# Straight-line steps instead of a loop, with v and y written in place and x in three buffers

## The chip, the cores and the metric

The kernel runs on one core of one Trainium2 chip. The metric is the device time of one execution in microseconds, the median of several runs; lower is better. Engines are named as the profile names them: PE (TensorE, with PEld for its weight loads), DVE (VectorE), ACT (ScalarE), POOL (GpSimd) and SP (SyncE, which here only issues DMAs).

## What is computed

The input x has 32 images of 16 x 16 pixels and 128 channels, all in float32. The reference does three things in turn:

```
x = x + grouped_conv3x3(group_norm(x)) + bias          # 8 groups of 16 channels
t = tokens of x                                        # 256 tokens per image, 128 channels
t = t + nystrom_attention(layer_norm(t))               # see below
t = t + small_net(layer_norm(t))                       # 7 layers of 40 on features of each token
```

The attention normalizes its input a second time, makes q, k and v by one 128 x 384 product, has 8 heads of 16 and 64 landmarks (means of four tokens), and computes

```
out = softmax(q kl') @ pinv(softmax(ql kl')) @ (softmax(ql k') @ v)  +  conv33_over_tokens(v)
t   = nx * omega + out @ w_out + b_out
```

where pinv is six rounds of a matrix iteration per head, and the convolution over 33 tokens of v is called the residual below.

## The kernel before

The 32 images are taken in 16 units of two (512 tokens, a tile of 128 partitions x 4 x 128). The program has a setup, a first half, which computes conv, q, k, v, and the landmark softmaxes, and a second half, which does the matrix iteration, the attention output and the small net. This change is to the setup and the first half, and to one line of the second.

The first half is a software pipeline written out by hand. `steps` (L381) calls `run(s, ...)` for s = -3 to 15 on every engine, and step s works on four units at once: x of unit s+3 is loaded, transposed by PE (`x_by_channel`, L464) and group-normalized; unit s+2 is convolved (`conv`), transposed back (`conv_by_token`) and added to x (`add_t`, L701); unit s+1 is layer-normalized, projected to q, k and v and stored; unit s goes through the landmark softmaxes and the product with v (`attn3_v`, L571). The order of the calls in `run` is the order on each engine; engines wait for each other through semaphores that count units. Steps -3 to 1 and 12 to 15 are written out in the program, and steps 2 to 11 are five rounds of a `Fori` loop with two steps in its body, on all five engines (L388 to L394). In the loop the unit number is a register, so waits and addresses are computed from it.

Names that the change touches:

- `xs` holds x of two units (L161). SP loads unit s+3 at the top of step s (`load`, L399) when `add_t` of unit s+1 has read the buffer. `add_t(s+1)` is one of DVE's last pieces in step s-1. Units 0 and 1 are loaded in the setup.
- On SP the first half begins with `toeplitz` (L403: 24 DMAs with two waits, which build the residual's matrices) and `late_loads` (L418); only then come the steps, so the load of unit 2 (step -1) and all later ones stand behind those.
- `copy_v` (L741) adds the bias to v in PSUM with four DVE instructions and writes `v_s`, which has pairs of heads of 32 columns and a 33rd column of ones. SP then copies the 32 columns to `v_all` by DMA (L441). `attn3_v` reads `v_s`; the residual and `add_res` (L1595, second half, POOL) read `v_all`.
- `make_y` (L964) makes y on POOL into `y_s`, and SP copies it to `y_all` by DMA (L446).
- In a step SP issues, in this order: the load of x(s+3), the store of q(s+1) to DRAM (waits for `copy_q`), the copies of v and y, the store of a(s) to DRAM (waits for POOL's `norm_attn2`).

Of the kernel before, what the change touches and what calls it, by code (L numbers as in the profile page):

```python
# [17 lines left out]
P = 128  # L18
# [14 lines left out]
FRONT = 3  # L33
SG = LM + D
# [55 lines left out]
def build(nc, x, conv_w, conv_b, ln_g, ln_b, w_qkv, w_out, b_out, res_k, omega, ffn_w, ffn_b, out):  # L90
# [13 lines left out]
    with ctx:  # L104
# [14 lines left out]
        v_all = sb("v_all", [P, NU * UT, C])  # L119
# [41 lines left out]
        xs = sb("xs", [P, 2, UT, C], actx)  # L161
# [7 lines left out]
        v_s = sb("v_s", [P, 2, UT, PAIRS, VS], actx)  # L169
        y_s = sb("y_s", [P, 2, UT, C], actx)  # L170
# [34 lines left out]
        s_x = sems("x_loaded", 2)  # L205
# [7 lines left out]
        def load_x(eng, u, par):  # L213
            eng.dma_start(xs[:, par, :, :], x_v[bass.ds(u, 1)].rearrange("u p t c -> p (u t) c")).then_inc(s_x[par], 16)

        with nc.Block() as block:
            @block.sync
            def _(eng):
                load_x(eng, 0, 0)
# [6 lines left out]
            def _(eng):  # L226
# [30 lines left out]
                eng.memset(v_s[:, :, :, :, 2 * D:VS], 1.0).then_inc(s_made, 1)  # L257
# [69 lines left out]
        s_y = sem("y_stored")  # L327
# [12 lines left out]
        s_vst = sems("v_stored", 2)  # L340
        s_yst = sems("y_stored_by_unit", 2)
# [27 lines left out]
        v_by_image = v_all[:, :, :].rearrange("p (i b) c -> p i b c", b=2)  # L369
# [1287 lines left out]
```

## Time and profile before

| | us |
|---|---|
| median of 3 runs | 951.51 (949.2 to 952.15) |
| the profiled execution | 955.19 |
| its span, first to last instruction | 953.5 |

| engine | busy us | share of the span |
|---|---|---|
| PE | 811.6 | 85% |
| DVE | 613.5 | 64% |
| ACT | 430.2 | 45% |
| POOL | 316.1 | 33% |

The setup ends at 12 us, the first half at about 389 us, and the rest is the second half. PE is busy most of the time and its granted clock is 0.953 of full speed as a mean over the span, so one asks where PE stands still and where its clock is low, stretch by stretch. The chain of waits that the profile follows back from the end stays on PE for the largest part of the second half; it does not reach into the first half, which therefore has to be read from the timeline, the waits and the table of stretches.

### The profile page before, as it was taken

The page shows a single profiled execution, that of the slowest core. Times are in us where ns is not written, and L with a number is a line of the kernel's source. Part 1 is how long each engine was busy: PE and PEld are TensorE (multiplying, and loading weights), DVE is VectorE, ACT ScalarE, POOL GpSimd, SP SyncE. Part 2 cuts the span into 40 slices and gives each one's busy share as a digit, 9 for nine tenths or more (in the row PEclk, how much of TensorE's full clock was granted, in tenths as well). Part 3 has the DMA queues.
Part 4 walks back from the last instruction along what each step waited for, and adds up shares of the span by engine and source line. Part 5 has one row for each costly group of instructions (what it writes and reads, how often), then busy time and mean ns, then how long its engine had stood idle before and what let it go on. Part 6 is the DMA issues. An engine that isn't in the chain of part 4 may idle for free.

```text
span 953.5 us, 34970 instructions
## 1 busy us (share of the span) xinstructions
PE 811.6 (85%) x14618; PEld 580.7 (61%) x14618; DVE 613.5 (64%) x2279; ACT 430.2 (45%) x937; POOL 316.1 (33%) x497
## 2 busy tenths in 40 slices
PE   3169888898899879799899899899999998998975
PEld 2045555555656554597767667767767768767552
DVE  3147686777777742478757666666667577487452
ACT  0024453455445451255445546545545545555433
POOL 1334454655655720200600701502403404206114
PEclk9679998999999979899999999999999999999987
DMA  4422232222322210201011010010010010010000
GB/s 136 106 56 57 58 82 74 67 55 76 89 55 69 78 57 1 67 1 47 3 29 41 3 46 25 4 46 25 2 47 25 2 46 25 2 47 3 23 2 22
DMA packets 86052, 40.54 MB, mean 43 GB/s; under 512 B 56748, under 2 KB 77740, under 8 KB 85932
## 3 DMA queue, kind: packets, MB, share of 16 engines
q1 hardware_dynamic: 85932, 38.80, 15.0%
q8 instruction: 92, 1.51, 0.7%
q14 instruction: 28, 0.23, 0.1%
HBM read 15.46 MB, written 15.21 MB: 32 GB/s over the span
## 4 chain that ended last, share of the span: by engine, by line
PE 40%; DVE 14%; POOL 2%; issue 1%; SPq 0%; ACT 0%; DVEq 0%; DMA 0%; POOLq 0%
PE psum L1163 19%; PE psum L1253 6%; PE psum L1202 4%; PE psum L1208 4%; PE psum L1219 2%; POOL o_t L1598 2%; DVE dt L1408 2%; PE psum L1249 1%; PE psum L1260 1%; DVE e L1436 1%; DVE mx L1435 1%; DVE bst L1455 1%; DVE st L1397 1%; DVE t L1452 1%; PE psum L1233 1%
## 5 line engine op out<-in xcount | busy, mean ns | idle before, releaser
L1163 PEld LDWEIGHTS psum<-dt,s2c 64*64 64x64 f32 x3072 | 114.1, 134 | 43.4 <-issue 43.3
L1163 PE MATMUL psum<-dt,s2c 64*64 64x80 f32 x3072 | 127.3, 233 | 15.0 <-DVE et L1410 15.0
L1315 ACT ACTIVATE s2c<-psum 128x256 f32<-128x256 f32 x192 | 73.8, 384 | 139.4 <-PE psum L1163 137.4
L1163 PE MATMUL psum<-st 64*64 64x80 f32 x3072 | 127.5, 235 | 2.0 <-DVE st L1426 1.4
L1163 PEld LDWEIGHTS psum<-st 64*64 64x64 f32 x3072 | 115.8, 137 | 18.0 <-issue 15.7
L1597 POOL TENSOR_TENSOR seen<-ones 128x1 f32<-128x1 f32 x16 | 3.1, 194 | 372.2 <-DVE o_t L1444 372.2
L1408 DVE SCALAR_TENSOR_TENSOR dt<-st,psum 128x256 f32<-128x256 f32 x192 | 79.2, 412 | 34.4 <-ACT s2c L1315 34.3
L1322 ACT ACTIVATE st<-psum 128x256 f32<-128x256 f32 x160 | 59.8, 384 | 54.0 <-PE psum L1163 52.3
L496 PE MATMUL psum<-pad,wconv 64*64 64x256 f32 x1152 | 78.1, 416 | 0.0
L1202 PE MATMUL psum<-klblk,b_q 128*128 128x512 f32 x128 | 68.2, 636 | 10.2 <-DVE e L1436 10.2
L891 ACT ACTIVATE e<-psum,nm 128x256 f32<-128x256 f32 x128 | 50.2, 475 | 56.6 <-DVE nm L753 56.2
L1426 DVE TENSOR_TENSOR st<-psum,et 128x64 f32<-128x64 f32 x160 | 32.9, 220 | 60.7 <-ACT st L1322 59.4
L496 PEld LDWEIGHTS psum<-pad,wconv 64*64 64x64 f32 x1152 | 44.5, 145 | 23.6 <-issue 11.5
L941 POOL TENSOR_TENSOR gr<-gve,mhalf 128x2 f32<-128x2 f32 x16 | 11.3, 709 | 128.4 <-DVE gve L693 128.4
L1606 POOL TENSOR_SCALAR xn<-t,bmv,brs 128x128 f32<-128x128 f32 x64 | 51.6, 816 | 1.5 <-issue 1.5
L1328 ACT ACTIVATE e<-e 128x512 f32<-128x512 f32 x64 | 40.1, 628 | 21.5 <-DVE e L1436 21.0
L1436 DVE TENSOR_TENSOR e<-psum,mx 128x512 f32<-128x512 f32 x64 | 44.3, 692 | 2.2
L753 DVE TENSOR_REDUCE nm<-psum 128x2 f32<-128x512 f32 x64 | 41.2, 685 | 5.6 <-PE psum L555 5.2
L1435 DVE TENSOR_REDUCE mx<-psum 128x8 f32<-128x512 f32 x64 | 43.6, 681 | 0.5 <-PE psum L1202 0.5
L468 PE MATMUL psum<-ident,xs 128*128 128x128 f32 x64 | 12.7, 332 | 35.7 <-DMA xs<-in_x 32.0
L1410 DVE TENSOR_TENSOR et<-psum,st 128x64 f32<-128x64 f32 x192 | 41.7, 217 | 0.0
L1409 DVE SCALAR_TENSOR_TENSOR dt<-st,psum 128x64 f32<-128x64 f32 x192 | 41.0, 214 | 0.0
(198 smaller groups left out, 1604.9 us busy)
## 6 DMA issues: line engine op xcount, KB each, us to landing
xs<-in_x SPq DMA_DIRECT2D x16, 256.0 KB, 3.6
q_dram<-qsb SPq DMA_DIRECT2D x16, 256.0 KB, 2.0
v_all<-v_s SPq DMA_DIRECT2D x16, 256.0 KB, 3.6
y_all<-y_s SPq DMA_DIRECT2D x16, 256.0 KB, 3.5
a_dram<-a_st SPq DMA_DIRECT2D x16, 256.0 KB, 3.4
aw<-a_dram SPq DMA_DIRECT2D x64, 64.0 KB, 2.4
b_q<-q_dram SPq DMA_DIRECT2D x16, 256.0 KB, 2.8
out<-fin SPq DMA_DIRECT2D x8, 512.0 KB, 3.3
```

Of the source, the lines that this page charges most:

```text
L496: ins = eng.matmul(ps_c[half][img * HALF_C:(img + 1) * HALF_C, 0:TOK], wconv[r, tap, r], pad[r, par, img, dy:dy + SIDE, dx:dx + SIDE], sta ...
L891: ins = eng.activation(e3[:, img, k, :], ring[b][:, img * TOK:(img + 1) * TOK], ACT.Exp, bias=nm3[:, 2 * k + img:2 * k + img + 1])
L1163: ins = eng.matmul(ps_p[q][r, i * SG:(i + 1) * SG], lhs[r, un, pr.start + i, 0:LM], rhs[r, un, pr.start + i, :], start=True, stop=True, sk ...
L1202: eng.matmul(ps_b[un][t % 2][:, :], b_q[:, un, t * P:(t + 1) * P], klblk[:, un, t // 2, :, :], start=True, stop=True).then_inc(s_sm[un], 1)
L1253: ins = eng.matmul(dst, fwm[:, n - 1, :], src[:, half, :], start=True, stop=True)
L1315: eng.activation(s2c[:, un, pr, :], src[:, :, 0:LM], ACT.Copy, scale=0.25).then_inc(s_s2, 1)
L1322: eng.activation(st[:, un, pr, 0:LM], src[:, :, 0:LM], ACT.Copy).then_inc(s_ec, 1)
L1408: eng.scalar_tensor_tensor(dt[:, un, pr, r], st[:, un, pr, r], 3.0, src[:, :, r], ALU.mult, ALU.add)
L1410: eng.tensor_tensor(et[:, un, pr, :], src[:, :, w], st[:, un, pr, w], ALU.add).then_inc(s_e, 1)
L1435: sim[un].done(eng.tensor_reduce(mx, src, AX.X, ALU.max))
L1436: eng.tensor_tensor(e1[:, un, t % 2, :].rearrange("p (h m) -> p h m", h=HEADS), src, mx.rearrange("p (h o) -> p h o", o=1).broadcast_to([P ...
L1606: eng.tensor_scalar(xn[:, un, t, :], t2[:, un, t, :], bmv[:, un, t, 0:1], brs[:, un, t:t + 1], ALU.subtract, ALU.mult)
```

## The change

All steps are written out; the loop is gone on all five engines, and with it the register arithmetic. `xs` has three buffers (XB = 3): units 0 to 2 are loaded in the setup, and unit s+3 is loaded at the top of step s when `add_t` of unit s has read its buffer. `v_all` now has the 33-column layout itself: `copy_v` is one DVE instruction that writes it, `attn3_v` reads it, and the residual and `add_res` read it with a pitch of 33 per pair of heads. `make_y` writes `y_all` directly. The two DMA copies and the waits for them are gone. The order of the calls in each engine's `run` is as before.

```
-        v_all = sb("v_all", [P, NU * UT, C])
+        v_all = sb("v_all", [P, NU * UT, PAIRS, VS])
-        xs = sb("xs", [P, 2, UT, C], actx)
+        xs = sb("xs", [P, XB, UT, C], actx)
-        v_s = sb("v_s", [P, 2, UT, PAIRS, VS], actx)
-        y_s = sb("y_s", [P, 2, UT, C], actx)
...
-                load_x(eng, 1, 1)
+                for u in range(1, XB):
+                    load_x(eng, u)
...
-                eng.memset(v_s[:, :, :, :, 2 * D:VS], 1.0).then_inc(s_made, 1)
+                eng.memset(v_all[:, :, :, 2 * D:VS], 1.0).then_inc(s_made, 1)
...
-            for s in range(-FRONT, 2):
-                at(s)
-            with eng.Fori(1, NU // 2 - 2, 1) as i:
-                for par in range(2):
-                    run(i * 2 + par, par, True, True, True, True, True)
-            for s in range(NU - 4, NU):
+            for s in range(-FRONT, NU):
                 at(s)
...
-                def load(u, par):
-                    since(eng, s_t, u, 2)
-                    load_x(eng, u, par)
+                def load(u):
+                    since(eng, s_t, u, XB)
+                    load_x(eng, u)
...
-                    if front and not (isinstance(u, int) and u + FRONT < 2):
-                        load(u + FRONT, 1 - par)
+                    if front and u + FRONT >= XB:
+                        load(u + FRONT)
                     if proj:
                         since(eng, s_qd, u + 1)
-                        eng.dma_start(q_dram[bass.ds(u + 1, 1)].rearrange("u p c -> p (u c)"), qsb[:, 1 - par, :])\
-                           .then_inc(s_qst[1 - par], 16)
-                        since(eng, s_vd, u + 1)
-                        eng.nop(nofuse=True)
-                        eng.dma_start(v_all[:, bass.ds((u + 1) * UT, UT), :].rearrange("p t (k c) -> p (t k) c", k=PAIRS),
-                                      v_s[:, 1 - par, :, :, 0:2 * D].rearrange("p t k c -> p (t k) c"))\
-                           .then_inc(s_vst[1 - par], 16)
-                        since(eng, s_y, u + 1)
-                        eng.nop(nofuse=True)
-                        eng.dma_start(y_all[:, bass.ds((u + 1) * UT, UT), :], y_s[:, 1 - par, :, :])                           .then_inc(s_yst[1 - par], 16)
+                        eng.dma_start(q_dram[u + 1], qsb[:, 1 - par, :]).then_inc(s_qst[1 - par], 16)
...
-                    stored(eng, s_x[par], u, par)
+                    eng.wait_ge(s_x[u % XB], 16 * (u // XB) + 16)
...
                     since(eng, s_v, u)
-                    stored(eng, s_vst[par], u, par, 2)
-                    for t in range(UT):
-                        ins = eng.tensor_tensor(v_s[:, par, t, :, 0:2 * D],
-                                                ps_t[:, t * C:(t + 1) * C].rearrange("p (k c) -> p k c", k=PAIRS),
-                                                vb[:, :].rearrange("p (k c) -> p k c", k=PAIRS), ALU.add)
-                    ins.then_inc(s_vd, 1)
+                    eng.tensor_tensor(v_all[:, u * UT:(u + 1) * UT, :, 0:2 * D],
+                                      ps_t[:, :].rearrange("p (t k c) -> p t k c", t=UT, k=PAIRS),
+                                      vb[:, :].rearrange("p (t k c) -> p t k c", t=1, k=PAIRS)
+                                      .broadcast_to([P, UT, PAIRS, 2 * D]), ALU.add).then_inc(s_vd, 1)
...
-                    stored(eng, s_yst[par], u, par, 2)
-                    eng.nop(nofuse=True)
+                    y = y_all[:, u * UT:(u + 1) * UT, :]
                     for t in range(UT):
...
-                    eng.tensor_tensor(o_t[:, un, :, :], o_t[:, un, :, :], v_all[:, bass.ds((g * 2 + un) * UT, UT), :],
-                                      ALU.add).then_inc(s_on[un], 1)
+                    o = o_t[:, un, :, :].rearrange("p t (k c) -> p t k c", k=PAIRS)
+                    u = g * 2 + un
+                    eng.tensor_tensor(o, o, v_all[:, u * UT:(u + 1) * UT, :, 0:2 * D], ALU.add).then_inc(s_on[un], 1)
```

## Rows read from the trace of the kernel before

**Rows 1.** The page, part 1: busy us of each engine (share) xinstructions

```profile
PE 811.6 (85%) x14618; PEld 580.7 (61%) x14618; DVE 613.5 (64%) x2279; ACT 430.2 (45%) x937; POOL 316.1 (33%) x497
```

**Rows 2.** Stretches cut at L468: length, PE PEld DVE ACT POOL busy, PEclk, DMA

```profile
27.50:50.58 23.08, 0.01 (x2) 0.00 (x1) 1.94 (x9) 0.83 (x2) 6.69 (x16) 0.57 0.47 119
...
67.56:87.66 20.10, 17.84 (x308) 11.56 (x308) 13.54 (x44) 7.87 (x17) 10.67 (x21) 0.90 0.25 67
87.66:107.70 20.04, 16.25 (x308) 10.75 (x309) 14.32 (x46) 10.58 (x24) 12.12 (x26) 1.00 0.26 68
107.70:127.75 20.05, 17.71 (x308) 11.39 (x309) 14.83 (x45) 7.94 (x17) 9.03 (x15) 0.91 0.25 68
...
147.51:168.60 21.09, 18.83 (x309) 11.89 (x309) 14.76 (x44) 8.30 (x19) 9.42 (x18) 0.86 0.23 62
...
223.52:241.80 18.28, 16.06 (x308) 10.64 (x309) 14.49 (x47) 9.44 (x21) 10.59 (x21) 1.00 0.26 72
...
296.52:314.23 17.71, 15.96 (x309) 10.62 (x309) 13.71 (x46) 9.22 (x20) 10.33 (x20) 1.00 0.22 62
```

**Rows 3.** Waits of PE, 87 to 300 us: total us, times, longest

```profile
PE psum L585 <- ACT e3t L901: 17.1, 11, 1.6
PE psum L468 <- DMA xs<-in_x: 5.1, 9, 1.5
PE psum L555 <- issue: 2.2, 6, 0.5
PE psum L595 <- issue: 1.9, 1, 1.9
PE psum L508 <- DVE v_s L745: 1.2, 8, 0.2
```

**Rows 4.** Timeline of PE: start, us, line, tiles, [idle before]

```profile
50.58 1.12 PE L468 MATMUL psum<-ident,xs 128*128 128x128 f32 x4 [23.07 <-DMA xs<-in_x]
...
87.66 0.65 PE L468 MATMUL psum<-ident,xs 128*128 128x128 f32 x4 [0.58 <-DMA xs<-in_x]
```

**Rows 5.** Timeline of SP's DMA issues

```profile
47.55 0.41 SPq L214 DMA_DIRECT2D xs<-in_x  x1
59.81 0.37 SPq L437 DMA_DIRECT2D q_dram<-qsb  x1
...
63.82 0.76 SPq L214 DMA_DIRECT2D xs<-in_x  x1
...
82.98 0.73 SPq L449 DMA_DIRECT2D a_dram<-a_st  x1
83.76 0.74 SPq L214 DMA_DIRECT2D xs<-in_x  x1
```

**Rows 6.** DMA, 100 to 110 us: instruction fetch packets; x's us to landing

```profile
q8 instruction: 2, 0.03, 1.6%
...
xs<-in_x SPq DMA_DIRECT2D x1, 256.0 KB, 5.2
```

**Rows 7.** Timeline of DVE and POOL near the end of step 0

```profile
80.26 0.88 DVE L745 TENSOR_TENSOR v_s<-psum,vb 128x128 f32<-128x128 f32 x4
81.17 1.00 DVE L697 SCALAR_TENSOR_TENSOR gnb<-gms,gr 128x2 f32<-128x2 f32 x1
...
80.42 0.71 POOL L941 TENSOR_TENSOR gr<-gve,mhalf 128x2 f32<-128x2 f32 x1 [7.67 <-DVE gve L693]
81.11 1.04 POOL L983 TENSOR_TENSOR a_st<-e,rr 128x512 f32<-128x512 f32 x1
```

**Rows 8.** Single lines: durations in ns, min/median/max

```profile
L762 DVE TENSOR_TENSOR e<-psum,mx x16: 691/691/692, 74.2 to 348.6; 128x512 f32<-128x512 f32 x16
...
L1598 POOL TENSOR_TENSOR o_t<-o_t,v_all x16: 1262/1272/1280, 456.7 to 921.6; 128x512 f32<-128x512 f32 x16
...
L1606 POOL TENSOR_SCALAR xn<-t,bmv,brs x64: 789/805/995, 469.3 to 936.8; 128x128 f32<-128x128 f32 x64
...
L972 POOL TENSOR_TENSOR y_s<-y_s,bo x16: 1262/1268/1369, 35.9 to 334.4; 128x512 f32<-128x512 f32 x16
```

More of the change, by code:

```diff
@@ L33 @@
 FRONT = 3
+XB = 3
 SG = LM + D
@@ L204, in build @@
         s_scaled = sem("weights_scaled")
-        s_x = sems("x_loaded", 2)
+        s_x = sems("x_loaded", XB)
         s_late = sem("late_weights_loaded")
@@ L211, in build, with load_x @@
                  (bo[:, :], b_out.partition_broadcast(P))]
-        def load_x(eng, u, par):
-            eng.dma_start(xs[:, par, :, :], x_v[bass.ds(u, 1)].rearrange("u p t c -> p (u t) c")).then_inc(s_x[par], 16)
+        def load_x(eng, u):
+            eng.dma_start(xs[:, u % XB, :, :], x_v[u]).then_inc(s_x[u % XB], 16)
         with nc.Block() as block:
@@ L218, in _ @@
             def _(eng):
-                load_x(eng, 0, 0)
+                load_x(eng, 0)
                 for dst, src in loads:
                     eng.dma_start(dst, src, allow_slow_non_contiguous=True).then_inc(s_w, 16)
-                load_x(eng, 1, 1)
+                for u in range(1, XB):
+                    load_x(eng, u)
                 eng.wait_ge(s_w, 16 * len(loads))
@@ L367, in build, with v_of_head @@
         s_c5 = sem("dve_landmark_steps")
-        v_by_image = v_all[:, :, :].rearrange("p (i b) c -> p i b c", b=2)
+        def v_of_head(h, b, rows=slice(0, P)):
+            c = (h % 2) * D
+            return v_all[rows, :, h // 2, c:c + D].rearrange("p (i b) c -> p i b c", b=2)[:, :, b, :]
         def res_bank(h, a):
@@ L464, in x_by_channel @@
                 def x_by_channel(u, par):
-                    stored(eng, s_x[par], u, par)
+                    eng.wait_ge(s_x[u % XB], 16 * (u // XB) + 16)
                     since(eng, s_pad, u, 1)
                     for t in range(UT):
-                        ins = eng.transpose(ps_x[:, t * P:(t + 1) * P], xs[:, par, t, :], ident[:, :])
+                        ins = eng.transpose(ps_x[:, t * P:(t + 1) * P], xs[:, u % XB, t, :], ident[:, :])
                     ins.then_inc(s_xt, 1)
@@ L585, in attn3_v @@
                                     ins = eng.matmul(ps_w[j * CT:(j + 1) * CT, o:o + VS], e3t[:, img, tile, c:c + CT],
-                                                     v_s[:, par, 2 * img + tile, p, :],
+                                                     v_all[:, u * UT + 2 * img + tile, p, :],
                                                      start=(tile == 0), stop=(tile == 1), skip_group_check=True)
@@ L645, in residual @@
                             ins = eng.matmul(res_bank(h, a)[:, :], toep[:, h, b, a * P:(a + 1) * P],
-                                             v_by_image[:, :, b, h * D:(h + 1) * D], start=(b == 0), stop=(b == 1))
+                                             v_of_head(h, b), start=(b == 0), stop=(b == 1))
                         ins.then_inc(s_res, 1)
@@ L658, in _ @@
                 eng.wait_ge(s_toep, 16 * HEADS)
-                for par in range(2):
-                    eng.wait_ge(s_vst[par], 16 * NU // 2)
                 for h in range(HEADS):
@@ L703, in add_t @@
                     eng.tensor_tensor(ts[:, par, :, :], ps_t[:, :].rearrange("p (t c) -> p t c", t=UT),
-                                      xs[:, par, :, :], ALU.add).then_inc(s_t, 1)
+                                      xs[:, u % XB, :, :], ALU.add).then_inc(s_t, 1)
                     since(eng, s_t, u)
@@ L827, in copy_residual @@
                     eng.wait_ge(s_res, 2 * h + 2)
-                    eng.tensor_copy(v_by_image[:, :, 1, h * D:(h + 1) * D],
+                    eng.tensor_copy(v_of_head(h, 1),
                                     res_bank(h, 1)[:, :].rearrange("p (i d) -> p i d", d=D)).then_inc(s_resd[1], 1)
@@ L929, in _ @@
                     eng.wait_ge(s_res, 2 * h + 2)
-                    eng.activation(v_by_image[:, :, 0, h * D:(h + 1) * D],
+                    eng.activation(v_of_head(h, 0),
                                    res_bank(h, 0)[:, :].rearrange("p (i d) -> p i d", d=D), ACT.Copy)\
@@ L965, in make_y @@
                     out_y.begin(u)
-                    stored(eng, s_yst[par], u, par, 2)
-                    eng.nop(nofuse=True)
+                    y = y_all[:, u * UT:(u + 1) * UT, :]
                     for t in range(UT):
-                        ins = eng.tensor_scalar(y_s[:, par, t, :], ts[:, par, t, :], lsc[:, par, 5, t:t + 1], lsc[:, par, 6, t:t + 1],
-                                                ALU.mult, ALU.add)
+                        ins = eng.tensor_scalar(y[:, t, :], ts[:, par, t, :], lsc[:, par, 5, t:t + 1],
+                                                lsc[:, par, 6, t:t + 1], ALU.mult, ALU.add)
                     out_y.done(ins)
-                    eng.tensor_tensor(y_s[:, par, :, :], y_s[:, par, :, :],
-                                      bo[:, :].rearrange("p (o c) -> p o c", o=1).broadcast_to([P, UT, C]), ALU.add).then_inc(s_y, 1)
+                    eng.tensor_tensor(y, y, bo[:, :].rearrange("p (o c) -> p o c", o=1).broadcast_to([P, UT, C]), ALU.add)
                     out_y.end()
@@ L978, in norm_attn2 @@
                     stored(eng, s_ast[par], u, par, 2)
-                    if isinstance(u, int) and u > 1:
-                        since(eng, s_cs, u, 2)
-                    elif not isinstance(u, int):
-                        since(eng, s_cs, u, 2)
+                    since(eng, s_cs, u, 2)
                     eng.tensor_tensor(a_st[:, par, :, :], e2[:, :, :], rr2[:, :].rearrange("p (n o) -> p n o", o=1)
```

5 lines of the change are left out of this document (removed).

## The prediction

> **What bounds the kernel now.** I read the page's busy shares first: PE is the busiest engine, with 85% [rows 1]. DVE, at 64%, is the next, so I look for time in which PE stands still or runs at a low clock. The chain of waits says nothing of the first half, so the table of stretches comes next, cut at the starts of `x_by_channel` (L468), one stretch for each step [rows 2]. Three things are to be seen there. First, from 27.50 to 50.58 PE does nothing at all: 23.08 us. Second, an ordinary step of the loop takes about 18.3 us with 16.06 us of PE at clock 1.00 (the row of 18.28 stands for the seven steps from 168.60 to 296.52), but the written-out step after the loop, which loads no x, takes 17.71. Third, steps 2 and 4 of the loop (107.70 and 147.51) take 20.05 and 21.09 with 17.71 and 18.83 us of PE for the same 308 matmuls, at a mean granted clock of 0.91 and 0.86, a mixture of the two levels. Ahead of both PE had stood still, as the waits below show. Step 1 (87.66) takes 20.04 with PE at 1.00 and only 16.25 us of it, so here the stop itself is counted.
>
> The waits of PE between 87 and 300 us name the causes [rows 3]: 5.1 us for x to land in 9 steps, 2.2 + 1.9 us "issue" (time in which PE waits for nothing that the profile shows) and 1.2 us for `copy_v`. The "issue" time sits where the loop begins its first round and where rounds begin. The largest item, 17.1 us before `attn3_v` (L585) for ACT's copies, is one that the change doesn't touch.
>
> Why x comes late is seen in SP's issues [rows 5]. The first load of a step, unit 2's, goes out at 47.55, behind the residual's matrices and the late weights, and PE gets it at 50.58 [rows 4]. Later loads go out behind the copies of v and y and the store of a.
>
> **The start.** With unit 2 loaded in the setup, PE does step -1 while SP is still at its matrices, and the first x that stands behind them is unit 3's. SP reaches it at 47.55 plus the q store of 0.37 us [rows 5], q(0) being long made by then, so it goes out at about 47.95. A load took 50.58 - 47.55 = 3.03 us to PE's start with nothing before it, and 67.56 - 63.82 = 3.74 with three DMAs before it [rows 2, 4, 5]. I take 3.5, since one DMA is before it: 51.45 where step 0's `x_by_channel` was at 67.56. Gain 16.1, between 15.9 and 16.6. It holds if step -1 and the start of step 0 fit ahead of 51.45. From the arrival of unit 2 to that of unit 3 the whole took 67.56 - 50.58 = 16.98, 3.74 of it and more spent on the load. Begun at about 28.5 it is over by 42 to 45, even with a wait of some 3 us for the token scales that the long stop used to hide. What is late next is thus still x, unit 3 now, and PE waits some 7 us for it.
>
> **Step 0** then starts from a stop as before, so I leave its lower clock (17.84 us of PE [rows 2]) and take off only the 0.58 us at its end [rows 4]: 0.6.
>
> **The loop's steps.** From 87.66 to 296.52 lie eleven steps, 208.86 us, from step 1's start to that of the step of 17.71 [rows 2]. In the new form each has the ordinary step without its x wait and without issue: 18.28 - 0.45 = 17.83, where 0.45 is (5.1 - 1.5) / 8, the mean wait without the long one [rows 2, 3]; the written-out step gives 17.71 and lacks the transposes of x (at most 0.65 us [rows 4], part of which lies under others). I take 17.8, so 195.8, and gain 13.1. The same from its parts: x 5.1 - 0.58, issue 4.1, and clock (17.71 - 16.06) + (18.83 - 16.06) = 4.4, together 13.0. The low clock followed the stop for issue (before 107.70) and the long wait for x (before 147.51), and I expect it to go with them.
>
> Is x in time? Its load now waits for `add_t` of two steps before, never late, so only SP's queue counts: it goes out behind a(s-1). In step 0 POOL ends that product at 81.11 + 1.04 = 82.15 [rows 7]; the store then goes out at once, since the v and y copies that held SP until 82.98 are gone, and takes 0.73, the load 3.03 to 3.74 [rows 5]. It lands between 85.9 and 86.65, and PE needed it at 87.66 - 0.58 = 87.08. So x is hidden by 0.4 to 1.2 us.
>
> **Edits that I cost at nothing.** `copy_v`: four instructions of 0.88 us become one; the nearest row is 0.691 for 128 x 512 from PSUM with a broadcast operand [rows 8], 0.19 less. But DVE's next piece, `gnb`, waits for POOL's `gr`, which ends at 81.13, and starts at 81.17 after a `copy_v` that ended at 81.14; it runs 1.00 us beside POOL's a product [rows 7]. PE's 1.2 us behind `copy_v` reappears as a longer wait at L585, whose copies on ACT don't depend on it. Bounds: 0 to a gain of 1.2. `make_y` has the same five instructions to another address. SP loses two DMAs in each step, for which nobody waits but x. The residual's reads and copies keep their runs of 16 columns, with another distance between them. The memset of the ones column is on POOL in the setup, where POOL waits long after it. The extra x load in the setup may hold up the last weight a little: 0 to 0.3 us, I take 0.1.
>
> **`add_res`** is on the path: PE waits for its o, 16 times 1.272 us. It now reads v with a gap of one column after each 32. POOL took 1.268 for y plus a broadcast row, 0.805 for a quarter of the size at L1606 [rows 8], which makes 3.22 at worst, and 1.04 for the a product with a repeated operand [rows 7]. The nearest is 1.268, so 0; bounds 16 x (1.04 - 1.27) = -3.7 and 16 x (3.22 - 1.27) = +31.2.
>
> The Trainium skill speaks against this read (SBUF — State Buffer, Specifications (TRN2)): SBUF has lines of 16 bytes, and each crossing into a new line pays a penalty. By that a run of 32 columns that starts off a line touches 9 lines for 8; an estimate from it is 1.43 for 1.272, 2.5 us over the 16, and the sum would be 27.2.
>
> **Sum.** 16.1 + 0.6 + 13.1 - 0.1 = 29.7 us. The profiled execution took 955.19 and becomes 925.5; the median of the runs is 951.51, 3.7 lower, and loses the same: **921.8 us**.
>
> **Rivals.**
> *A, x is still late.* Straight-line code must be fetched all along. In the one stretch of the loop's start where fetch packets ran beside x's load, the load took 5.2 us to land [rows 6] rather than some 3.6. Then x lands at up to 82.15 + 0.73 + 5.2 = 88.1, 1.0 us after PE's 87.08; 0.8 us in eleven steps is some 9 us: 930.6. Against it: packets are few, so not every load meets one.
> *B, slower: fetch holds up PE in each step.* If the "issue" stop of step 1 is the price of new code and not of the loop, every one of the ten former loop steps pays it and the clock behind it: (20.04 + 20.05) - 2 x 18.3 = 3.5 each, 35 us, and the time is 951.5 - 29.7 + 35 = 956.8. It decides from 3.0 us a step. Against it: the written-out step of 17.71 shows no such stop, nor does step 0, with its 17.84 us of PE and 0.58 + 1.6 us of waits in 20.10. The Trainium skill (Runtime: NRT & Kernel Launch, Instruction fetch mechanics) also says that sequential code is fetched ahead and that a taken branch breaks this.
> *C, the start gives nothing*, because step -1, run beside the matrices' DMAs, is held by something the stop hid, so that step 0 begins as late as before: 951.5 - 13.6 = 937.9. For it speaks only that step -1 never ran there.
> *D, `add_res` at its upper bound*: 951.5 - 29.7 + 31.2 = 953.0, no change. For it: L1606; against it: its operands are of another kind.
>
> **Chances.** The forecast 0.76, with its own range 917 to 926 (x up to 0.4 late in eleven steps on one side; `copy_v`'s 1.2 and POOL's 3.7 on the other); A 0.12, B 0.05, C 0.03, D 0.04. A measurement of this kernel tells about 0.3%, 3 us, from no change. Faster by more: 0.91; within: 0.04 (D); slower: 0.05 (B). For 8 in 10 I take 915 to 931, which has the forecast's range and A's.
>
> **What would show it.** In the changed profile L468 waits for x once long, ending near 51, and PE's wait that ended at 50.58 is gone; the steps after step 0 are equal, 17.7 to 17.9 us, at clock 1.00, without "issue" before L555 and L595; L585 still waits for ACT, some 1.6 us; L1598 stays at 1.27; the second half is as long as before. The prediction fails if L468 waits in most steps (A), if "issue" stops stand in the written-out steps (B), if step 0's x comes after 60 (C), or if L1598 is longer (D).

## The result, and the profile of the changed kernel

The changed kernel takes 940.15 us where the kernel before takes 955.09, medians of 20 runs of each, taken in turn. The ratio is 0.9829, with an interval of 0.9808 to 0.9851: faster by 16.3 us (14.2 to 18.3). The ratio leaves out two runs of the changed kernel (947.81 and 952.79) that fell in a slower state, and it is not that of the medians, which differ by 14.9 us. The prediction said 29.7 us less and 921.8 us, and its range ended at 931. The base is not the miss: the first three runs of the kernel before were 3.6 us below its median of 20, and 955.09 - 29.7 = 925.4 is still 15 us too low.

The profiled execution of the changed kernel took 933.79 us, the shortest of its 20, while the one of before (955.19) is a usual one. So single terms are read below from this trace, and what varies from one execution to the next also from three more traces of the same program. First the page, its span, its busy line and the fetch queue (packets, MB, share):

```profile
span 931.9 us, 34286 instructions
...
PE 810.2 (87%) x14618; PEld 578.8 (62%) x14618; DVE 609.4 (65%) x2231; ACT 429.1 (46%) x937; POOL 314.9 (34%) x497
...
q8 instruction: 111, 1.82, 0.8%
```

PE is as busy as before [rows 1], in a span 21.6 us shorter. A fetch packet is 1.82 MB / 111 = 16 KB. Next the stretches, cut as before at `x_by_channel` (now L452), with the columns of [rows 2]:

```profile
27.50:53.68 26.18, 13.56 (x122) 7.46 (x121) 10.52 (x40) 6.41 (x13) 15.44 (x35) 0.75 0.46 117
53.68:73.14 19.46, 17.83 (x308) 11.54 (x309) 12.70 (x40) 7.64 (x16) 6.03 (x9) 0.90 0.13 42
73.14:91.85 18.71, 16.18 (x319) 10.73 (x309) 14.73 (x44) 9.89 (x22) 11.61 (x22) 1.00 0.14 44
...
127.86:145.45 17.59, 15.97 (x312) 10.59 (x308) 13.00 (x42) 8.88 (x20) 9.88 (x19) 1.00 0.15 48
...
163.05:183.65 20.60, 17.46 (x318) 11.37 (x309) 13.89 (x43) 9.21 (x20) 12.57 (x27) 0.92 0.13 41
183.65:202.98 19.33, 17.71 (x315) 11.45 (x309) 14.48 (x43) 9.21 (x20) 8.41 (x14) 0.90 0.13 43
...
238.25:257.67 19.42, 16.26 (x318) 10.47 (x308) 13.70 (x43) 9.21 (x20) 12.23 (x25) 1.00 0.13 43
...
337.94:374.48 36.54, 30.25 (x109) 12.66 (x101) 10.09 (x26) 4.93 (x8) 4.34 (x7) 0.96 0.04 9
374.48:931.90 557.42, 506.97 (x9616) 386.92 (x9616) 373.92 (x1518) 274.63 (x608) 137.63 (x150) 0.97 0.09 24
```

Three things are to be seen. Step 0 begins at 53.68 where it began at 67.56 [rows 2]: 13.9 us, the largest part of the gain. An undisturbed step takes 17.59, better than the 17.8 forecast (six of the eleven steps from 73.14 to 275.27 take 17.6 or 17.7). But the other five take 18.4 to 20.6, and the waits of PE from 73 to 300 us (total, times, longest) say why:

```profile
PE psum L569 <- ACT e3t L881: 19.6, 12, 1.7
PE psum L579 <- issue: 2.7, 3, 1.3
PE psum L539 <- issue: 1.5, 1, 1.5
PE psum L569 <- issue: 0.8, 1, 0.8
PE psum L480 <- issue: 0.7, 1, 0.7
```

The wait for x and the wait for `copy_v` of [rows 3] are both gone. What stands there is "issue", 5.7 us of it where before had 4.1, and no longer where rounds of a loop begin. PE's timeline shows one conv behind such a stop and, further on, a burst of `attn3_v` (L569) broken off in its midst:

```profile
53.68 1.12 PE L452 MATMUL psum<-ident,xs 128*128 128x128 f32 x4 [8.20 <-DMA xs<-in_x]
...
164.40 2.39 PE L480 MATMUL psum<-pad,wconv 64*64 64x256 f32 x40 [0.70 <-issue]
...
178.73 1.17 PE L569 MATMUL psum<-v_all,e3t 128*32 128x33 f32 x115 [1.62 <-ACT e3t L881]
180.73 0.44 PE L569 MATMUL psum<-v_all,e3t 128*32 128x33 f32 x13 [0.82 <-issue]
...
184.69 3.67 PE L480 MATMUL psum<-pad,wconv 64*64 64x256 f32 x40
```

115 of the burst's 128 matmuls run, PE stops for 0.82 us with the last 13 to come, and from there until about 187 it runs at the lower level: the conv takes 3.67 where it takes 2.39 at full clock. Behind the stop of 0.70 at 164.40, and behind those of 0.90 (91.62), 0.55 (127.70) and 1.53 (256.68), the clock did not fall.

The residual and the last addition, each by its line (ns, min/median/max), the one longer than before and the other shorter than in [rows 8]:

```profile
L629 PE MATMUL psum<-v_all,toep x64: 592/615/721, 337.9 to 368.5; 128*128 128x512 f32 x64
...
L1575 POOL TENSOR_TENSOR o_t<-o_t,v_all x16: 1171/1178/1188, 436.8 to 899.3; 128x512 f32<-128x512 f32 x16
```

### The profile page after: what moved, and what is told of

Read it like the earlier page. It is cut to its first block, busy times and chain, and to the rows that moved or that the text cites. A ratio compares the mean times of both kernels' runs of the same rounds, so it can differ in the third digit from the quotient of the medians.

```text
span 931.9 us, 34286 instructions
## 1 busy us (share of the span) xinstructions
PE 810.2 (87%) x14618; PEld 578.8 (62%) x14618; DVE 609.4 (65%) x2231; ACT 429.1 (46%) x937; POOL 314.9 (34%) x497
## 3 DMA queue, kind: packets, MB, share of 16 engines
q1 hardware_dynamic: 50604, 30.41, 11.2%
q8 instruction: 111, 1.82, 0.8%
## 4 chain that ended last, share of the span: by engine, by line
PE 40%; DVE 15%; POOL 2%; issue 1%; SPq 0%; ACT 0%; DVEq 0%; DMA 0%; POOLq 0%
PE psum L1138 19%; PE psum L1228 6%; PE psum L1177 4%; PE psum L1183 3%; POOL o_t L1575 2%; PE psum L1194 2%; DVE dt L1383 2%; DVE e L1411 1%; PE psum L1224 1%; PE psum L1235 1%; DVE mx L1410 1%; DVE bst L1430 1%; DVE st L1372 1%; DVE t L1427 1%; PE psum L1208 1%
## 5 line engine op out<-in xcount | busy, mean ns | idle before, releaser
L1138 PEld LDWEIGHTS psum<-st 64*64 64x64 f32 x3072 | 115.3, 136 | 17.3 <-issue 15.2
L480 PE MATMUL psum<-pad,wconv 64*64 64x256 f32 x1152 | 75.9, 407 | 0.7 <-issue 0.7
L1303 ACT ACTIVATE e<-e 128x512 f32<-128x512 f32 x64 | 40.1, 628 | 21.6 <-DVE e L1411 21.1
L569 PE MATMUL psum<-v_all,e3t 128*32 128x33 f32 x2048 | 21.5, 200 | 24.4 <-ACT e3t L881 23.6
L877 ACT ACTIVATE e<-e 128x512 f32<-128x512 f32 x16 | 10.1, 630 | 66.8 <-DVE e L742 66.8
```

The costliest lines, as they stand in the source:

```text
L480: ins = eng.matmul(ps_c[half][img * HALF_C:(img + 1) * HALF_C, 0:TOK], wconv[r, tap, r], pad[r, par, img, dy:dy + SIDE, dx:dx + SIDE], sta ...
L1138: ins = eng.matmul(ps_p[q][r, i * SG:(i + 1) * SG], lhs[r, un, pr.start + i, 0:LM], rhs[r, un, pr.start + i, :], start=True, stop=True, sk ...
```

## The experiments

The theory, F: written out, PE's instructions are fetched all along in blocks of 16 KB, and where a block ends shortly behind the burst of `attn3_v`, which runs through 128 matmuls and as many weight loads in 1.29 us, the next block is not there yet. Rivals: the stops come from transfers, of x or of a (D); or from the changed layouts or buffers; or writing out is free and the lost time is elsewhere. The ratios, each to the kernel before on the same chip; "steps" is the time of the eleven steps 1 to 11, in the profiled execution:

| run | ratio (95%) | steps, us |
|---|---|---|
| after_again | 0.9882 (0.9856 to 0.9907) | 210.9 |
| phase128, the same program | 0.9855 (0.9820 to 0.9890) | 211.2 |
| phase_in, the same program | 0.9825 (0.9792 to 0.9859) | 201.0 |
| loop_only | 1.0196 (1.0167 to 1.0226) | 221.5 |
| start_only | 0.9867 (0.9842 to 0.9891) | 208.7 |
| pe_loop | 0.9948 (0.9924 to 0.9972) | 209.9 |
| xb4 | 0.9740 (0.9696 to 0.9784) | |
| x_away | 0.9771 (0.9723 to 0.9820) | |
| split | 0.9698 (0.9665 to 0.9730) | |
| split_xb4 | 0.9672 (0.9633 to 0.9712) | |
| phase_real | 0.9873 (0.9811 to 0.9935) | |
| lock_good | 0.9941 (0.9906 to 0.9977) | |
| lock_bad | 0.9988 (0.9959 to 1.0018) | 217.4 |
| pitch36 | 0.9824 (0.9784 to 0.9864) | |
| pe_loop_best | 0.9620 (0.9584 to 0.9657) | |

**after_again**, the changed kernel once more. A stop that stands just ahead of a step's first product is counted with that step.

> The changed kernel once more, unaltered: its profiled execution of 933.79 us was the shortest of 20, whose median was 940.15, so a second trace is to show where executions differ. Theory F (fetch: PE stops in written-out code where the boundary between two fetched blocks of its instructions falls behind the burst of 128 small matmuls of attn3_v): the stops called issue stand in the same steps as in the first trace (2, 4, 6, 7, 11, 13, 15), 7 us in all with 0.5 to 1.6 each, and their lengths vary by some 1 us each. Theory S (start): the executions differ in the chain that builds the residual's matrices, so PE's first long wait ends anywhere between 51 and 58 us. Time 938 to 941.

The stops stand at the same instructions as in the first trace, and there is one more, at a place where the first had none:

```profile
91.16 0.30 PE L579 MATMUL psum<-hind,a_st 128*32 128x2 f32 x13 [0.87 <-issue]
128.04 0.23 PE L579 MATMUL psum<-hind,a_st 128*32 128x2 f32 x4 [1.18 <-issue]
...
182.49 0.32 PE L569 MATMUL psum<-v_all,e3t 128*32 128x33 f32 x13 [0.82 <-issue]
220.54 0.26 PE L569 MATMUL psum<-v_all,e3t 128*32 128x33 f32 x4 [2.35 <-issue]
```

The median, 944.13, is above the 938 to 941 expected. Step 0's x comes at 53.33, so executions do not differ by the start. They differ by the stops and the clock behind them. Eleven undisturbed steps would be 11 x 17.6 = 193.6 us. This trace has 210.9: 7.5 us of stops within the eleven steps, and 9.7 us more of PE's busy time than 15.97 a step. The first trace has 202.1: 4.5 of stops and 3.2 of busy time in the two steps around 180.73.

**phase128 and phase_in** were to shift PE's stream by 128 empty instructions ahead of the first half, in the setup and at the steps:

```diff
+                for _n in range(128):
+                    eng.nop(nofuse=True)
                 steps(eng, run)
```

> The changed kernel with 128 empty instructions at the head of PE's stream, where PE waits for the weights anyway: half a fetched block. Theory F: the positions of the block boundaries behind the start of the burst move by half a block, from 310, 328, 344, 230, 264, 280, 280 instructions in steps 2, 4, 6, 7, 11, 13, 15 to ones that do no harm, and the stops called issue turn up in steps 3, 5, 8, 10 and 12 instead; the time stays within 6 us of the changed kernel. Rival D (the stops come from the transfers of a and x that run beside the burst): the stops stay in the steps where they are.

> The changed kernel with 128 empty instructions in PE's own first-half code, just ahead of its steps. 128 of them in the setup's code had left every stop at its place in the stream. Theory F2 (blocks are counted from the head of the first half's code, and a stop comes where a boundary of 256 instructions falls 230 to 345 instructions behind the start of the burst): the stops leave steps 2, 4, 6, 7, 11, 13, 15 and stand in steps 3, 5, 8, 10, 12. Rival D (place in the step and the transfers that run there decide): they stay. Total time within 6 us of the changed kernel in either case.

Both pages count 34286 instructions, as the changed kernel's: the empty ones are not in the program, so neither run tests anything of F. They count as two more executions of the changed kernel, with stops at the places above. Over the four traces the eleven steps took 202.1, 210.9, 211.2 and 201.0, mean 206.3: 12.7 us over the undisturbed ones.

**loop_only**, the kernel before with its steps written out in all programs and nothing else: of the change's edits, the one that puts `for s in range(-FRONT, NU)` in the loop's place.

> The kernel before with its loop written out on all engines and nothing else changed (two x buffers, v and y still copied by DMA). Theory F: the loop's own stops go (4.1 us of issue and 4.4 us of low clock behind the stops), and stops for fetch come in their place, 5 to 9 us with 3 to 5 us of low clock, so the ratio to before is 0.996 to 1.004. Rival P (as predicted: written-out code has no such stops): 8.5 us less, ratio 0.991, and every step from 2 to 11 takes 18.2 to 18.4 us.

Neither the theory's ratio nor the rival's held: it is 2.0% slower. PE's stops stand at the same places of the stream as in the changed kernel, before the last 13 and the last 4 of `column_sums` (L590 here), then in the burst (L580) and so on:

```profile
106.79 0.30 PE L590 MATMUL psum<-hind,a_st 128*32 128x2 f32 x13 [1.35 <-issue]
147.42 0.27 PE L590 MATMUL psum<-hind,a_st 128*32 128x2 f32 x4 [2.23 <-issue]
...
203.21 0.32 PE L580 MATMUL psum<-v_s,e3t 128*32 128x33 f32 x13 [0.81 <-issue]
```

So the stops need neither the layout of v nor x's three buffers nor v and y in place. Writing out brings them.

**pe_loop**, the same, but PE keeps the loop; every other engine's program is written out.

```diff
-        def steps(eng, run):
+        def steps(eng, run, looped=False):
...
+            if not looped:
+                for s in range(-FRONT, NU):
+                    at(s)
+                return
...
-                steps(eng, run)
+                steps(eng, run, True)
```

> The kernel before, with the loop written out on DVE, ACT, POOL and SP and kept on PE alone. All written out, it took 1.0196 of the time of before. Theory F (what writing out costs is PE's own fetch of instructions): PE's loop body of two steps stays on the chip, so the stops called issue are those of the loop again (about 4 us) and the ratio is 0.997 to 1.004. Rival O (the cost lies in the other engines' streams, or in the transfers): the ratio stays over 1.012.

0.9948 against 1.0196: 2.5% of the time hang on whether PE's own stream is looped. Writing out all the others gains a little, though in these traces not in the eleven steps, which take 209.9 us (208.86 in the kernel before). Its undisturbed steps take 18.07. The fetch queue shows the difference directly. From 146 to 295 us the changed kernel and then pe_loop:

```profile
q8 instruction: 19, 0.31, 0.9%
```

```profile
q8 instruction: 1, 0.02, 0.0%
```

In the kernel before, no such packet at all was fetched in that stretch: PE's loop stays on the chip. Over the whole execution pe_loop has 92 of these packets, as the kernel before, and loop_only 111, as the changed kernel: they are PE's.

**start_only**, the loop kept everywhere and x of unit 2 loaded in the setup into a buffer of its own:

```diff
-        xs = sb("xs", [P, 2, UT, C], actx)
+        xs = sb("xs", [P, 3, UT, C], actx)
...
                 load_x(eng, 1, 1)
+                load_x(eng, 2, 0)
...
-                    if front and not (isinstance(u, int) and u + FRONT < 2):
+                    if front and not (isinstance(u, int) and u + FRONT < 3):
```

> The kernel before, loop and all, in which only unit 2 of x gets a buffer of its own and is loaded in the setup. Theory: all of the start's gain and nothing else, 13.5 to 16.5 us, the first long wait for x then stands before unit 3 and ends at 50 to 54 us; ratio 0.983 to 0.986, nearly the whole of the change's 0.983. Rival (the start gives little because step -1 beside the matrices' transfers is slow): under 8 us, ratio over 0.991.

```profile
54.41 1.12 PE L481 MATMUL psum<-ident,xs 128*128 128x128 f32 x4 [9.69 <-DMA xs<-in_x]
```

0.9867, beside 0.9882, 0.9855, 0.9825 and 0.9829 for the changed kernel: within their intervals the start alone gives what the whole change gives. It is just over the 0.986 expected, and the wait ends at 54.41, not by 54. Its eleven steps, 208.7, are those of before (208.86).

**phase_real** shifts PE's stream after all, by 32 products of two columns, 128 instructions (the page counts 34414):

```diff
+                for _n in range(32):
+                    eng.matmul(ps_w[0:CT, 300:302], gavg[:, 0:CT], hind[:, :], start=True, stop=True, skip_group_check=True)
                 steps(eng, run)
```

> The changed kernel with 32 more two-column products into unused columns, 128 PE instructions, just ahead of the first half's steps. The earlier try with empty instructions left them out of the program (34286 instructions as in the changed kernel), so it was a repeat of the changed kernel; this one has 34414. Theory F2 (a stop comes where a boundary between fetched blocks of 256 instructions lies 230 to 345 instructions behind the start of attn3_v's burst): in four traces of the changed kernel the stops lay in front of the last 13 and 4 of column_sums' products, the first of the convolution, the last 13 and 4 of the burst, the last 4 of sim and the last 28 of column_sums, in steps 2, 4, 6, 7, 9, 11, 13, 15; moved by half a block they leave all these places and turn up in steps 3, 5, 8, 10, 12. Rival D (the step and its transfers decide): same steps, same places. Time within 8 us of the changed kernel.

No stop stays at its place; the new ones lie in steps between:

```profile
74.18 0.32 PE L579 MATMUL psum<-hind,a_st 128*32 128x2 f32 x18 [1.33 <-issue]
...
112.65 0.29 PE L579 MATMUL psum<-hind,a_st 128*32 128x2 f32 x9 [1.15 <-issue]
...
208.40 0.34 PE L569 MATMUL psum<-v_all,e3t 128*32 128x33 f32 x9 [2.71 <-issue]
...
249.57 2.08 PE L539 MATMUL psum<-ksb,qpair 32*128 32x256 f32 x8 [2.56 <-issue]
```

Nothing else was changed, neither a transfer nor a wait. This settles that the place in the stream decides. The stops ahead of steps 1 and 14 were not named beforehand.

The places, counted in PE's instructions from the burst's first (a matmul and its weight load are two; behind the 128 of the burst come 8 of `sim`, 32 of `column_sums`, 4 of `x_by_channel` and the conv): in the changed kernel 310, 328 and 344, then 230, 248, 264 and 280; here 300, 318 and 336, then 238, 256 and 272. Along a row the stops are two steps apart and move by 16 to 18 each time. That is what blocks of 256 give: two steps are 1262 instructions in the trace (616 matmuls, as many weight loads [rows 2], and 30 that wait for semaphores), and 5 x 256 - 1262 = 18. Where the block ends at another place, between conv and burst or early in the burst, no stop over 0.2 us is seen.

The traces tie each stop to a block and to its packet. Count all PE's instructions from the first, the waits included: in the 13 traces in which PE's steps are written out, 91 stops called issue last over 0.2 us between 60 and 380 us, and every one stands at a multiple of 256 plus 192 to 195. Every one also ends 1.2 to 1.6 us after a 16 KB packet of q8 has landed: the stop at 180.73 in the first trace stands behind 4801 instructions, and its packet ran from 177.56 to 179.22. From a packet's start to PE's next product it is 2.2 to 3.3 us, where the burst takes 1.29 for 256 instructions. This also sets a stop's length. The block end of 220.54 in after_again had its packet landed at 219.03; in the first trace that packet landed at 217.20, and PE, which came to the place at 219.04, did not stop.

**x_away** asks rival D: four buffers for x, and the load issued behind the store of q, far from the burst's end.

```diff
-XB = 3
+XB = 4
...
-                    if front and u + FRONT >= XB:
-                        load(u + FRONT)
                     if proj:
...
+                        if XB <= u + XB < NU:
+                            load(u + XB)
```

> Four buffers of x as in xb4, and the load of x goes out behind the store of q, some 3 us before that of a, so that x's transfer is over when PE comes to the burst. xb4 had 0.974 of before, with 8.5 us of stops called issue. Theory F2 (a block is asked for too late, whatever else is moved): the stops stay at the same places with 7 to 10 us in all, ratio 0.970 to 0.978. Rival D (the transfers of x and a beside the burst hold up the fetched block): the stops fall under 5 us, ratio under 0.968.

The stops stay where they were, 8.4 us in all. D falls for x; the store of a stays beside the burst here, but it did so in phase_real too, where the stops went to other steps.

**xb4** has only the four buffers (the one line above).

> The changed kernel with four buffers of x (XB = 4), units 0 to 3 loaded in the setup. Theory S: the wait of 7 to 11 us for unit 3 in step 0 goes, unit 4 is needed only some 18 us later and is there; 7 to 9 us less than the changed kernel, ratio to before 0.976 to 0.980. Rival (the setup's one more load and the next wait take it back): 0.984 or more.

Unit 3's x no longer stands behind the matrices: step 0 starts at 45.00 instead of 53.3, and the ratio falls from 0.983 to 0.974, more than expected. Its stops sum to 8.5 us.

**split** lets the burst wait for ACT's copies one image at a time:

```diff
-                    for k in range(4):
-                        since(eng, s_e3t[k], u)
                     for img in range(2):
+                        for k in range(2):
+                            since(eng, s_e3t[2 * img + k], u)
```

> The changed kernel, in which attn3_v waits for ACT's copies of each image by itself, so that the first image's 64 matmuls run while ACT still copies the second's. Theory: of the 1.62 us that PE waits there in each step, 0.64 go (half of the burst's 1.29), 10 us over 16 steps; the burst is cut in two, so a fetched block lasts longer and the stops called issue shrink from 7 to 10 us to under 5, with less low clock behind them. Ratio to before 0.965 to 0.976. Rival (the burst is paced by ACT either way and the stops stay as they are): 0.980 to 0.985.

The waits of PE from 60 to 300 us (total, times, longest):

```profile
PE psum L569 <- ACT e3t L881: 12.7, 13, 1.0
PE psum L569 <- issue: 2.6, 2, 1.6
PE psum L539 <- issue: 0.9, 1, 0.9
```

The largest wait of [rows 3], which the change left alone, shrinks from 1.62 us a step to about 1.0. The stops shrink as well, to 4.2 us in all: half of the burst is done earlier and the fetch has that time. This fits F, but it is an argument, not a test.

**split_xb4** has both edits.

> The changed kernel with attn3_v's waits split by image and four buffers of x. If the two gains add (split 0.970, xb4 0.974, against about 0.985 for the changed kernel): ratio 0.957 to 0.964. If the start's gain is lost again in waits for later units: 0.967 or more.

0.9672, stops 3.5 us. It is better than either alone, but the two gains do not add up to 0.957 to 0.964.

**lock_good and lock_bad** were to make two steps a multiple of the block, so that the block's end stays at one place of each second step: in lock_good 226 instructions behind the burst's start, in lock_bad 250, just ahead of its end. Two more products in each step go into conv's bank, which changes its result, and 15 or 9 stand ahead of the steps:

```diff
+                    if tap == 1 and u >= 2:
+                        extra(2, ps_c[0])
...
+                extra(9)
                 steps(eng, run)
```

> The changed kernel with two extra two-column products in each of steps 0 to 13 (8 PE instructions, so a step has 640 instead of 632, two and a half blocks of 256) and 15 ahead of the steps (60 instructions). Theory F2: a block boundary then lies 98 and 226 instructions behind the start of the burst in turn; at 226 the stop is 0.3 to 0.8 us, at 98 + 256 under 0.4. Stops under 4.5 us in all, no stop over 1 us in steps 2 to 12, ratio to before 0.972 to 0.981 for the changed kernel's 0.983 to 0.988, though the added products cost some 1.5 us. Rival: stops as in the changed kernel, 7 to 10 us, with some over 1.5.

> The same with 9 products (36 instructions) ahead of the steps instead of 15: the boundaries lie 122 and 250 instructions behind the start of the burst in turn. Theory F2: in each second step (2, 4, 6, 8, 10, 12) a stop of 1.9 to 2.4 us in front of the burst's last three or four products, and a low clock behind it; 12 us of stops and 8 to 14 us of low clock, so 10 to 22 us more than lock_good, ratio 0.987 to 1.003. Rival (the stops are hidden by what PE would wait for anyway): the two times agree within 4 us.

The contrast did not come off: 0.5% lies between them, with intervals that overlap: about what lock_bad's rival said, though not for its reason, as both have a stop in every second step at first. lock_good's block ends came 10 and more instructions later than designed, at 236 to 244, and stopped PE all the same (its trace is of an execution of 957.72 us, one of the longer of its twelve):

```profile
89.22 0.38 PE L576 MATMUL psum<-v_all,e3t 128*32 128x33 f32 x10 [2.12 <-issue]
...
134.53 0.27 PE L576 MATMUL psum<-v_all,e3t 128*32 128x33 f32 x9 [2.19 <-issue]
```

So the last products of the burst are no safe place, which the expectation had taken them for. lock_bad's block ends came later too, in `sim`. It gives the price of a stop within one trace, since steps with and without one alternate. Two of its stops, and three stretches:

```profile
89.81 2.08 PE L546 MATMUL psum<-ksb,qpair 32*128 32x256 f32 x7 [1.51 <-issue]
...
171.85 0.80 PE L546 MATMUL psum<-ksb,qpair 32*128 32x256 f32 x5 [1.50 <-issue]
```

```profile
71.28:92.35 21.07, 17.93 (x322) 11.66 (x313) 14.52 (x44) 9.57 (x21) 13.35 (x29) 0.94 0.12 40
92.35:112.24 19.89, 18.26 (x319) 11.57 (x313) 13.08 (x42) 8.88 (x20) 7.70 (x12) 0.89 0.13 42
...
172.94:190.94 18.00, 16.36 (x322) 10.69 (x312) 14.76 (x43) 9.22 (x20) 8.89 (x16) 1.00 0.14 47
```

The undisturbed step is 18.00, with the two products. The ten steps from 71.28 to 268.59 take 197.3, 17.3 more than ten such, with five stops of 1.56 us on average (7.8): 3.5 us a stop, about half of it clock. The first stop shows it: at 89.81 the rest of `sim` runs at the lower level, and the step behind has 18.26 us of PE for 16.36. Behind the one of 171.85, as long, nothing follows.

**pitch36** asks the layout: the pitch of v's groups 36 columns instead of 33.

```diff
+VP = 36
...
-        v_all = sb("v_all", [P, NU * UT, PAIRS, VS])
+        v_all = sb("v_all", [P, NU * UT, PAIRS, VP])
```

> The changed kernel with 36 columns per pair of heads in v_all instead of 33 (three of them unused), so that each run of 32 columns begins at a multiple of 16 bytes. Theory L (the residual's products read more lines of 16 bytes in a run of 16 columns that begins off a line, for the heads 2 to 7): all 64 products of the residual take 592 ns again, where the changed kernel has 615 in the middle and up to 721, and the stage is 1.1 us shorter. add_res: 1.178 us stays if any gap makes it faster than 1.272, and goes back if it is the odd start. Time within 4 us of the changed kernel.

```profile
L630 PE MATMUL psum<-v_all,toep x64: 592/592/697, 343.2 to 372.7; 128*128 128x512 f32 x64
...
L1576 POOL TENSOR_TENSOR o_t<-o_t,v_all x16: 1262/1274/1277, 440.6 to 904.4; 128x512 f32<-128x512 f32 x16
```

Both lines are back at the durations of before. The pitch of 33 costs the residual's stretch 1.1 us (36.54, and 35.43 in the kernel before) and saves `add_res` 16 x 0.096 = 1.5; the ratio, 0.9824, does not see it.

**pe_loop_best** puts together what the runs showed: PE alone keeps its loop, units 2 and 3 are loaded in the setup to buffers of their own, the waits are split by image, y is written in place, v goes by DMA behind x's load, and x is loaded twice, into two buffers for PE's transposes and three for `add_t`.

```diff
+                for u in range(1, 4):
+                    load_x(eng, u)
...
-                steps(eng, run)
+                steps(eng, run, True)
...
+                        for k in range(2):
+                            since(eng, s_e3t[2 * img + k], u)
```

> The loop kept on PE alone and written out elsewhere; units 2 and 3 of x loaded in the setup into buffers of their own; x loaded twice, for PE's transposes into two buffers and for add_t into three, so that PE's copy never waits for DVE; y in place; v still copied by DMA, behind the loads; attn3_v's waits split by image. Theory F: in the ten steps of PE's loop there is no fetch, no stop of more than 0.5 us but the first round's 1.9, and a step takes 17.1 to 17.7 us where the written-out split takes 17.1 to 20.5; ratio 0.950 to 0.958, faster than split_xb4. Rival (the double load of x and v's copy crowd the queues, x is late again): ratio over 0.960.

0.9620, 917.98 us: faster than both kernels and than every other run here, though its interval overlaps split_xb4's. PE's waits from 60 to 300 us hold no wait for x, and "issue" ahead of `sim` is what it was in the loop before:

```profile
PE psum L597 <- ACT e3t L915: 11.1, 13, 0.9
PE psum L567 <- issue: 2.1, 6, 0.5
```

It is still less than expected: the ratio is where the rival had it, without the rival's late x, and steps take 17.1 to 18.6. Part of that is clock, which falls to the lower level three times in these steps; the rest stays open.

## Why the prediction was wrong

**The start**: right in its mechanism. PE does step -1 beside the matrices and then waits for unit 3's x; it waits 2.8 us for the token scales on the way, as foreseen. The size was 16.1, and the four traces give 13.9, 14.2, 14.7 and 14.2. In the first, x goes out at 50.13 instead of 47.95; from there to PE's start it takes 3.55 where I took 3.5. Two terms are behind the difference. The extra x load in the setup held up the last weight by 0.55 us where I took 0.1, and SP issued the residual's eight DMAs in 11.19 us where the kernel before took 8.66:

```profile
20.82 11.19 SPq L407 DMA_DIRECT2D band<-in_res_k  x8
```

```profile
20.26 8.66 SPq L412 DMA_DIRECT2D band<-in_res_k  x8
```

I took SP's pace from one trace; over the runs this item lies between 6.9 and 11.2. Everything behind it on SP, x too, moves with it.

**Step 0**: 19.46 us, forecast 19.5.

**x in time**: right, and rival A with its late x falls. No step from 73 to 300 us waits for x, in any of the four traces.

**The eleven steps: the step that failed.** The prediction let them gain 13.1 us, since x's wait, the "issue" and the low clock would go. x's wait went, and undisturbed steps are even 0.2 us better than forecast. But "issue" and low clock came back in other places: the term measures 6.7 us in the first trace and 208.86 - 206.3 = 2.6 on the mean of the four. That is 10.5 us of the 13.4 by which the gain was missed; the start accounts for 1.8.

One line of the term was misread. The stop of 1.90 us at the end of step 1 was put down to the first round of the loop:

```profile
107.40 0.30 PE L595 MATMUL psum<-hind,a_st 128*32 128x2 f32 x14 [1.90 <-issue]
```

It stands behind 1729 of PE's instructions and ends 1.47 us after a packet has landed. The changed kernel's first stop, at 91.62, stands behind 1729 as well: the same block's end. So this stop was the price of new code already in the kernel before, which is the condition that rival B named; what was the loop's own is the 2.2 us ahead of `sim`, and those went.

What took the gain is rival B's mechanism, the fetch of new code, which I had priced at 35 us and given a chance of 0.05. Its sign in the trace, "issue" ahead of the sums and of `sim` in written-out steps, is there. It came at about a third of that price, 12.7 us on the mean, because it strikes only where a block ends behind the burst, not in each step; so the gain of the start outlives it. The argument against it was too thin. I took the step of 17.71 and step 0 as proof that new code is free. They were two samples of a thing that has a period: whether a written-out step stops depends on where in it a block happens to end. Counted in the trace of before, with the semaphore waits, a block ends 176 instructions behind the burst's start in step 0 and 200 behind it in the step of 17.71, outside the 222 to 344 in which stops were seen; in step 1 it is 313, and there PE stopped. That the two samples were clean was luck of place. The question to put was how often a block ends (the page of before counts 92 fetch packets of 16 KB in all, the changed kernel's 111), how many instructions a step has, and what PE does there.

The Trainium skill (Runtime: NRT & Kernel Launch, Instruction fetch mechanics) says that crossing from one block of 256 instructions to the next is mostly hidden. It was cited against rival B, by its sentence on taken branches. The blocks agree with the 16 KB of a packet and the 256 instructions between stops. The hiding holds at most block ends, but not at those that come late in the burst or behind it, where PE stops for up to 3.0 us (loop_only).

**`copy_v`**: within its bounds. PE's wait for it went (0.15 us in each of eight steps), and the wait behind for ACT is 1.62 instead of 1.56, so some 0.1 us a step may be left of it.

**`add_res` and the residual**: both costed at nothing, both wrong by a little, with opposite signs, -1.5 and +1.1. The Trainium skill's rule (SBUF — State Buffer, Specifications (TRN2)), a price for each crossing into a new line of 16 bytes, would have made `add_res` longer (by 1.9 us, an estimate from it, and not 2.5, as one run in four starts on a line); the trace has it shorter, 1.178 for 1.272. It agrees in direction for PE's reads in the residual (615 for 592), where I had not applied it. Why POOL is faster off the line stays open; that the pitch decides is shown.

**The sum** from the traces, the start and the eleven steps as means of four, the rest from the first: start 14.3, step 0 0.6, the eleven steps 2.6, the steps behind them -0.5 (62.17 to 62.67 us up to the residual), residual -1.1, second half 2.0 (559.38 to 557.42), together 17.9. The runs measure 16.3, with 14.2 to 18.3.

Open is why the same packet comes late in some executions (the place at 220.54 has 2.35 us in two of the four traces and no stop in the other two), why the clock falls behind some stops and not behind others as long, and why split and xb4 together gain less than the sum of their gains.

## What to carry to other kernels

When a loop is written out, count the instructions of its busiest engine against the fetch packets, and look where a block ends relative to bursts of short instructions. A few clean written-out steps prove nothing, because the place moves from step to step, and a stop at a loop's entrance is not the loop's until its place among the blocks is known. The loop can stay on that engine alone while the others are written out. And before pricing many small gains in a loop, look for one stop at the start: here one early load gave about all that the change did.

## What the runs showed of the hardware

- PE, with 256 short instructions in 1.29 us, outruns its fetch: stops of up to 3.0 us where a 16 KB block ends 222 to 344 instructions behind the burst's start, none over 0.2 us at other places of the written-out steps. Each of the 91 ends 1.2 to 1.6 us after a packet has landed.
- Such a stop costs more than its length where the granted clock falls behind it: 3.5 us for 1.56 in lock_bad, with conv at 3.67 to 4.54 us instead of 2.39 in the changed kernel's four traces.
- POOL adds two operands faster when one of them has runs of 32 columns at a pitch of 33 instead of 32 or 36: 1.178 us for 1.272 and 1.274.
